# Down sums on VectorE before GpSimd, a gate unit ahead of the down units, and a dense output projection by row tiles

### Which function is being tuned?

```python
q, k, v = (proj(wq), proj(wk), proj(wv))
q = (q @ fq1_w.T + fq1_b) * (q @ fq2_w.T + fq2_b)
k = (k @ fk1_w.T + fk1_b) * (k @ fk2_w.T + fk2_b)
# per chunk of 64 rows: state = cumsum(k.T v), shifted by one chunk
o = q @ state + tril(q @ k.T) @ v                 # q scaled by dk ** -0.5
o = o * rsqrt(mean(o * o) + 1e-5) * norm_w
x = layernorm(x + o @ wo.T)                       # the output projection

xn = (x - mean(x)) / sqrt(var(x) + 1e-8)
s = 127.0 / max(abs(xn))
xq = clip(round(s * xn), -128, 127) / s
p = silu(xq @ sign(W_g).T) * (xq @ sign(W_u).T)   # gate and up, 2048 -> 8192
x = layernorm(x + p @ sign(W_d).T)                # down, 8192 -> 2048
```

### What does the change do?

The 16 O units go. The output projection is computed as 32 dense blocks of 128 rows x 512 columns (`output_block`), each of 16 matmuls with 512 columns, in PSUM banks 0 to 5 in turn. VectorE adds each whole block to the residual rows (`add_rows`); the sums of blocks for wo and for the attention output, the copies by ScalarE and the adds by GpSimd of these units are gone. Norm, quantisation and turning go row tile by row tile, interleaved with the blocks, and the memory plan is new, with wo in 64 KB per partition and the ring slots and `acc` elsewhere. In a D unit VectorE adds its block first and GpSimd adds its copy behind it; VectorE then waits only for the GpSimd adds of the same tile in the part before. The gate unit (q + 1, 0) stands between the last up unit of part q and its first down unit. The last row tile of the output is scaled by VectorE. The core of the diff:

```diff
-for _j in range(4):
-    for _o in range(4):
-        _add("O", NO, (_j, _o))
+_add("G", NG, (0, 0))
 for _q in range(8):
     for _k in range(4):
-        _add("G", NG, (_q, _k))
+        if _k > 0:
+            _add("G", NG, (_q, _k))
         _add("U", NU, (_q, _k))
+    if _q < 7:
+        _add("G", NG, (_q + 1, 0))
     for _o, _j in ([(o, j) for o in range(4) for j in range(4)] if _q < 7 else
                    [(o, j) for o in range(2) for j in range(4)] + [(o, j) for j in range(4) for o in (2, 3)]):
...
-        wo_v = [at(f"wo_s{i}", r, 14336, F16)[:, :].rearrange("p (b d j) -> p b d j", b=7, d=8)
-                for i, r in enumerate((R0, R1, R2, R3))]
+        wo_v = [at(f"wo_s{i}", r, 8192, F16)[:, :].rearrange("p (d o) -> p d o", d=16)
+                for i, r in enumerate((R0, R0 + 16384, R0 + 32768, R2))]
         ofm = at("ofm", R4, 16384, F16)[:, :].rearrange("p (h d t) -> p h d t", h=2, d=16)
-        to_v = at("to_s", R6, 6144, F16)[:, :].rearrange("p (a b d t) -> p a b d t", a=2, b=3, d=8)
-        u_v = at("u_s", R5, 8192, F32)[:, :].rearrange("p (a o) -> p a o", a=4)
-        xqT = at("xqT", R0, 12288, F16)[:, :].rearrange("p (b d t) -> p b d t", b=3, d=8)
-        places = (R1, R1 + 14336, R2, R0)
+        u_v = [at(f"u_s{i}", r, 2048, F32)[:, :] for i, r in enumerate((R0 + 49152, R2 + 16384, R5, R5 + 8192))]
+        xqT = at("xqT", R3 + 16384, 12288, F16)[:, :].rearrange("p (b d t) -> p b d t", b=3, d=8)
+        places = (R5 + 16384, R0, R0 + 43008, R3 + 16384)
         ring = [at(f"ring{i}", r, 7168, BF16) for i, r in enumerate(places)]
         ring_v = [t[:, :].rearrange("p (b d j) -> p b d j", b=7, d=8) for t in ring]
         down_v = [t[:, :].rearrange("p (b d j) -> p b d j", b=7, d=4) for t in ring]
-        X0 = R2 + 14336
-        acc = [at(f"acc{i}", X0 + 8192 * i if i < 4 else R5 + 8192 * (i - 4), 2048, F32) for i in range(8)]
-        praw = at("praw", X0 + 32768, 8192, F16)[:, :].rearrange("p (h d t) -> p h d t", h=2, d=8)
-        pT1 = at("pT1", R0 + 24576, 2048, F16)[:, :].rearrange("p (d t) -> p d t", d=4)
-        pT2 = at("pT2", X0 + 49152, 2048, F16)[:, :].rearrange("p (d t) -> p d t", d=4)
+        acc = [at(f"acc{i}", r, 2048, F32)
+               for i, r in enumerate((R5, R5 + 8192, R2, R2 + 8192, R2 + 16384, R3, R3 + 8192, R0 + 30720))]
+        praw = at("praw", R0 + 14336, 8192, F16)[:, :].rearrange("p (h d t) -> p h d t", h=2, d=8)
+        pT1 = at("pT1", R2 + 24576, 2048, F16)[:, :].rearrange("p (d t) -> p d t", d=4)
+        pT2 = at("pT2", R0 + 38912, 2048, F16)[:, :].rearrange("p (d t) -> p d t", d=4)
...
+        sD = [[at(f"sd{i}{b}", M + 2048 * (2 * i + b), 256, F32) for b in range(2)] for i in range(3)]
...
+                elif v == 0:
+                    e.wait_ge(m_av, 32)
                 else:
-                    e.wait_ge(m_x, NO[3, (1, 1, 2)[v]] + 1)
+                    e.wait_ge(m_op, 28 + (1, 3)[v - 1])
+                    e.wait_ge(m_xq, 5)
                 e.dma_start(out=ring[slot(v)][:, 0:4096], in_=use_rows(v)).then_inc(m_wl[slot(v)], 16)
-            for j in range(4):
-                for o in range(4):
-                    n = NO[j, o]
-                    ua, ub = u_v[:, 2 * (j % 2), :], u_v[:, 2 * (j % 2) + 1, :]
-                    lo, hi = slice(o * 512, o * 512 + 256), slice(o * 512 + 256, o * 512 + 512)
-                    if o == 0:
-                        for h in range(2):
-                            e.wait_ge(m_xr[2 * (j % 2) + h], 16 * (j // 2 + 1))
-                    e.wait_ge(m_s1, n + 1)
-                    e.tensor_tensor(ua[:, lo], sS[0][n % 2][:, :], ua[:, lo], op=ALU.add).then_inc(m_us, 1)
-                    e.wait_ge(m_s7, n + 1)
-                    e.tensor_tensor(ub[:, hi], sS[1][n % 2][:, :], ub[:, hi], op=ALU.add).then_inc(m_us, 1)
-                    e.wait_ge(m_s2, n + 1)
-                    e.tensor_tensor(ua[:, hi], sS[2][n % 2][:, :], ua[:, hi], op=ALU.add).then_inc(m_us, 1)
-                    if (j, o) == (3, 2):
-                        load_ring(0)
-                        load_ring(1)
+            load_ring(0)
+            load_ring(1)
             load_ring(2)
...
                 kind, key = UNITS[n]
                 if kind == "D":
                     q, o, j = key
-                    i = 3 * ROW_OF[n]
                     lo, hi = slice(o * 512, o * 512 + 256), slice(o * 512 + 256, o * 512 + 512)
-                    if (q, o, j) == (0, 0, 0):
-                        e.wait_ge(m_yb, 16 * 8)
                     e.wait_ge(m_s1, n + 1)
-                    e.tensor_tensor(acc[j][:, lo], sS[0][n % 2][:, :], acc[j][:, lo],
+                    e.wait_ge(m_c11, n + 1)
+                    e.tensor_tensor(acc[j][:, lo], sD[0][n % 2][:, :], acc[j][:, lo],
+                                    op=ALU.add).then_inc(m_us, 1)
+                    e.wait_ge(m_s2, n + 1)
+                    e.wait_ge(m_c21, n + 1)
+                    e.tensor_tensor(acc[j][:, hi], sD[2][n % 2][:, :], acc[j][:, hi],
                                     op=ALU.add).then_inc(m_us, 1)
                     e.wait_ge(m_s7, n + 1)
-                    e.tensor_tensor(acc[j + 4][:, hi], sS[1][n % 2][:, :], acc[j + 4][:, hi],
-                                    op=ALU.add).then_inc(m_us, 1)
-                    e.wait_ge(m_s2, n + 1)
-                    e.tensor_tensor(acc[j][:, hi], sS[2][n % 2][:, :], acc[j][:, hi],
+                    e.wait_ge(m_c22, n + 1)
+                    e.tensor_tensor(acc[j + 4][:, hi], sD[1][n % 2][:, :], acc[j + 4][:, hi],
                                     op=ALU.add).then_inc(m_us, 1)
...
+                if n == NG[0, 0]:
+                    e.wait_ge(m_xqt, 12)
...
+            def output_block(L, o):
+                i = 4 * L + o
+                bank = i % 6
+                if o == 0:
+                    if L == 0:
+                        e.wait_ge(m_ofl, 32)
+                    e.wait_ge(m_ov, 25 + L)
+                if L == 0:
+                    e.wait_ge(m_wol[o], 16)
+                if i >= 6:
+                    e.wait_ge(m_oa, i - 5)
+                else:
+                    n = NQ[3, 7, i // 3]
+                    e.wait_ge(m_c11, n + 1)
+                    e.wait_ge(m_c21, n + 1)
+                    e.wait_ge(m_c22, n + 1)
+                    e.wait_ge(*c12_done(n))
+                for d in range(16):
+                    mm = e.matmul(PS[bank][:, :], ofm[:, L % 2, d, (L // 2) * 128:(L // 2 + 1) * 128],
+                                  wo_v[o][:, d, :], start=(d == 0), stop=(d == 15))
+                mm.then_inc(m_op, 1)
...
+            m = PAIR_OF[n]
+            p3(n)
+            output_block(0, 0)
+            turn_outputs(26)
+            scores(27)
+            output_block(0, 1)
+            outputs(27)
+            output_block(0, 2)
             turn_outputs(27)
-            p3(n - 1)
-            p6(n)
-            p2(n)
+            output_block(0, 3)
             features(m, 1)
-            p4(n)
-            p5(n)
+            output_block(1, 0)
             features(m, 0)
-            with_attention(NO[0, 1], 28)
-            n = NO[0, 2]
-            p1(n)
+            output_block(1, 1)
+            scores(28)
+            output_block(1, 2)
+            outputs(28)
+            scores(29)
+            output_block(1, 3)
+            outputs(29)
...
+            for L in range(5, 8):
+                output_block(L, 0)
+                turn_rows(L - 2, 0)
+                turn_rows(L - 2, 1)
+                output_block(L, 1)
+                turn_rows(L - 2, 2)
+                turn_rows(L - 2, 3)
+                output_block(L, 2)
...
+            for n in range(NG[0, 0], NUNIT):
+                kind, key = UNITS[n]
+                if n == NG[0, 0]:
+                    p1(n)
+                    p7(n)
+                    p6(n)
+                    p2(n)
+                    p4(n)
+                    p5(n)
+                elif kind in "GU":
+                    early_last(n)
+                elif n == ND[7, 0, 0]:
+                    e.wait_ge(m_c11, n)
+                    p1(n)
+                    p3(n - 1)
+                    p2(n)
+                    e.wait_ge(m_pt, 16 * 8)
+                    p7(n)
+                    p6(n)
+                    p4(n)
+                    p5(n)
+                else:
+                    if key[1:] == (0, 0):
+                        e.wait_ge(m_pt, 16 * (key[0] + 1))
+                    plain(n)
             p3(NUNIT - 1)
...
+            def copy_free(n, done, i):
+                if n >= 2:
+                    e.wait_ge(done, n - 1)
+                if n >= 2 and UNITS[n - 2][0] == "D":
+                    e.wait_ge(m_us, 3 * ROW_OF[n - 2] + i)
             def copy_s1(n):
...
+            def add_rows(L, o):
+                i = 4 * L + o
+                u = u_v[L % 4][:, o * 512:(o + 1) * 512]
+                if o == 0:
```

(244 more changed lines are left out.)

487 lines of the change are left out of this document (121 added, 366 removed).

### What did one profiled run look like?

One profiled execution on the slowest core, in us unless ns is written; L12 is line 12 of the kernel. 1 busy time (PEld: TensorE's weight loads), 2 busy tenths in 40 slices (PEclk: granted clock), 3 DMA queues, 4 the chain that ended last, 5 costly groups with the idle time before them and its releaser, 6 DMA issues.

```text
span 2753.6 us, 54444 instructions; the slowest of 8 cores (2721.3 to 2753.6 us)
## 1 busy us (share of the span) xinstructions
PE 2411.1 (88%) x17904; PEld 1712.9 (62%) x17904; DVE 1490.0 (54%) x2663; ACT 1170.4 (43%) x2251; POOL 549.2 (20%) x776
## 2 busy tenths in 40 slices
PE   3999999998999999758498998989989798897985
PEld 2888788877887888646345546455454544546443
DVE  3554545455545554456645555555555555555565
ACT  0223223332333333435564555545555454554544
POOL 2220112101210210012102205032140412305022
PEclk8999789999999999989699999999999999999997
DMA  9875754646514221422553453444434344353432
GB/s 167 170 148 122 134 101 101 123 144 126 146 63 154 70 74 60 152 91 109 167 135 67 77 92 62 79 75 78 77 71 84 66 88 73 67 92 62 83 71 123
DMA packets 42332, 278.49 MB, mean 101 GB/s; under 512 B 16688, under 2 KB 16688, under 8 KB 16720
## 3 DMA queue, kind: packets, MB, share of 16 engines
q0 software_dynamic: 19312, 159.66, 33.1%
q1 hardware_dynamic: 22176, 106.96, 11.5%
q10 hardware_dynamic: 576, 8.39, 0.8%
HBM read 389.42 MB, written 53.48 MB: 161 GB/s over the span
## 4 chain that ended last, share of the span: by engine, by line
PE 70%; DVE 11%; issue 8%; POOL 5%; ACT 3%; DMA 3%; DVEq 1%; ACTq 0%; POOLq 0%; SPq 0%
PE ps L624 65%; POOL acc L503 2%; DMA wv_s<-wv 2%; DVE acc L2008 2%; POOL acc L500 1%; DMA x_s<-x 1%; POOL acc L497 1%; ACT ss L1114 1%; DVE sl L1981 1%; DVE praw L1988 1%; PE ps L758 1%; PE ps L743 1%; PE ps L738 1%; DVE x_s L1521 1%; DVE lnc L1824 1%
## 5 line engine op out<-in xcount | busy, mean ns | idle before, releaser
L624 PE MATMUL ps<-ofm,ring 128*128 128x512 f16 x2048 | 471.9, 380 | 23.1 <-DVE praw L1988 15.2
L624 PE MATMUL ps<-x_s,wk_s 128*128 128x256 f16 x3584 | 440.0, 279 | 58.7 <-DMA x_s<-xs 24.4
L624 PE MATMUL ps<-wv_s,x_s 128*128 128x256 f16 x3584 | 443.9, 278 | 13.9 <-DVE wv_s L1498 8.5
L624 PEld LDWEIGHTS ps<-x_s,wk_s 128*128 128x128 f16 x3584 | 354.1, 100 | 116.3 <-issue 65.6
L1371 ACT ACTIVATE ring<-ring 128x1024 bf16<-128x1024 bf16 x384 | 398.5, 1048 | 0.0
L624 PE MATMUL ps<-ring,praw 128*128 128x256 bf16 x2048 | 293.5, 277 | 118.3 <-DVE acc L2008 60.6
L624 PEld LDWEIGHTS ps<-wv_s,x_s 128*128 128x128 f16 x3584 | 354.1, 100 | 66.6 <-issue 16.5
L624 PEld LDWEIGHTS ps<-ofm,ring 128*128 128x128 bf16 x2048 | 198.2, 98 | 271.3 <-issue 42.4
L624 PE MATMUL ps<-xqT,ring 128*128 128x512 f16 x1536 | 352.4, 379 | 0.0
L2008 DVE SCALAR_TENSOR_TENSOR acc<-ps,acc 128x256 f32<-128x256 f32 x512 | 206.8, 421 | 235.7 <-PE ps L624 119.0
L1100 ACT ACTIVATE ss<-ps 128x256 f32<-128x256 f32 x288 | 110.0, 382 | 510.4 <-PE ps L624 510.3
(11 more groups left out here) (167 smaller groups left out, 2834.0 us busy)
## 6 DMA issues: line engine op xcount, KB each, us to landing
x_s<-x SPq DMA_DIRECT2D x24, 2048.0 KB, 13.2
ring<-wg POOLq DMA_DIRECT2D x32, 1024.0 KB, 8.4
ring<-wu POOLq DMA_DIRECT2D x32, 1024.0 KB, 8.4
ring<-wd POOLq DMA_DIRECT2D x32, 1024.0 KB, 8.4
x_s<-xs POOLq DMA_DIRECT2D x8, 2048.0 KB, 21.0
x<-x_s SPq DMA_DIRECT2D x8, 2048.0 KB, 10.4
wk_s<-wk POOLq DMA_DIRECT2D x8, 1024.0 KB, 7.5
wv_s<-wv POOLq DMA_DIRECT2D x4, 2048.0 KB, 12.4
```

What stands on the lines that cost most here:

```text
L624: mm = e.matmul(PS[bank][:, 0:width], lt, rt, start=(first and dt == 0), stop=(last and dt == depth - 1), skip_group_check=True)
```

### What were the times without the change?

| what | value |
|---|---|
| median of 3 runs | 2762.72 us |
| profiled execution, its own time | 2755.11 us |
| its span, slowest core (core 3) | 2753.6 us |
| spans of the 8 cores | 2721.3 to 2753.6 us |
| PE busy (matmul) | 2411.1 us, 88% |
| DVE busy | 1490.0 us, 54% |
| ACT busy | 1170.4 us, 43% |
| POOL busy | 549.2 us, 20% |
| mean granted TensorE clock, cores 0 to 7 | 0.954 to 0.969 |
| share of the chain that ended last | PE 70%, DVE 11%, issue 8%, POOL 5%, ACT 3%, DMA 3% |

### Did it help?

Run time went down by 7.5%.

The changed kernel took 2545.82 us (median of 4 runs, 2544.08 to 2562.37) against 2759.85 us for the kernel before (now the median of 4 runs); the ratio is 0.925, with a 95% interval of 0.919 to 0.932. In a later session the same kernel gave 0.925 (0.916 to 0.935). By the first ratio that is 207 us less, where the prediction had 85. Comparisons leave out executions in which the cores of one die ran slower than the others.

The account below looks back on a forecast made before the run. The prediction took TensorE to bound the kernel in both changed stages. Its terms, 40 + 8 - 11 + 40 + 20, summed to 97 us, of which 85 us were kept, giving 2678 us, with a range of 2640 to 2722 us.

Parts of the forecast that it names:

- the two places: Output projection and feed-forward network: the stages where TensorE's standing time was to be won back.
- The order of the adders: Feed-forward down units: VectorE frees the banks first, giving back two thirds of TensorE's 60.6 us of waits, 40 us.
- The gate unit: Feed-forward, ahead of first down units: covers seven of eight waits, 24 us, 20 counted as part becomes ring-weight waits.
- The output projection: Dense blocks: 40 us of waits and 8 us at the stage's end gained, 11 us lost to more TensorE work.
- The waits: Output projection: 53 us for copies and sums nearly go; some return for rows, banks or wo loads; 40 counted.
- The end of the stage: Output projection's end: norm, maximum and quantisation stay serial, but for one row tile, not two; 8 of 17 us gained.
- 11 us of extra work: Output projection: 512 matmuls with 512 columns replace 896 with 256; TensorE works 6 to 16 us more, 11 taken.
- a lower clock under denser work: Whole kernel: with waits coming back elsewhere, the reason for keeping 85 us of the 97 us summed.
- The reserve of 12 us: Whole kernel: 97 us summed, 85 kept, for waits that come back elsewhere and a lower clock.
- row tiles in series: Rival: VectorE/ScalarE chain in series with each block; with late adds, over 100 us new waits, 2785 us; slower: 0.04.
- late adds by GpSimd that hold the copy buffers: Rival: with the serial row tiles, gives TensorE over 100 us of new waits, kernel near 2785 us; chance of slower 0.04.

### Why was the prediction wrong in its size?

The direction and the two places were right; the time of 2545.82 us was 132 us below the forecast, since 85 us were forecast and 207 to 214 came (by the ratio, and by the difference of the medians). The steps:

**The order of the adders, counted as 40 us, gave 66 to 76.** The forecast took two thirds of the 60.6 us that TensorE waited for the down sums. With VectorE ahead of GpSimd as the only change to the kernel before (and what it needs: own buffers for the copies, and the last part's statistics one unit later), the feed-forward stretch fell by 66.2 us, from 1380.4 to 1314.2 us; with GpSimd put ahead again in the changed kernel it rose by 75.7 us. This is the main cause of the measured outcome, the largest single part of the 193.6 us by which the eight cores' mean span fell from 2733.6 to 2540.0 us. The chain in a down unit before was copy by ScalarE, add by GpSimd (0.73 us), add by VectorE (0.42 us), then the bank for TensorE; the add by GpSimd has no claim on the bank, and taken out of that chain it costs TensorE nothing. There was no reason to discount the wait: with the order alone changed, 60.8 us became 1.2. Even so the gain of that kernel was 66 and not 76 us; 13.5 us of new waits for ScalarE's copies at the end of the kernel stand against it, where the kernel before had 6.7 us and the changed kernel has 1.5.

**A stop of TensorE costs more than the idle time that stands beside it.** This was not in the sum at all. Eight matmuls with 256 columns that follow one another take 0.875 us (0.109 each), but a single one is listed with 0.273 us: the last one before a stop must run out, and the profile counts that as busy. In the kernel before, 8 matmuls started at 1468.92 and the next at 1470.25, with 0.29 us of idle: 1.33 us for 0.875 us of work, so the stop cost 0.455, not 0.29. The difference, 0.165 us, is what the Trainium skill, "TensorE: Matmul & The Clock Gate", section "Single matmul latency", gives as the constant of a lone matmul at the fast clock (166 ns); the trace agrees. The 0.455 us are measured from start to start; how they divide into idle and run-out rests on the profile's ends of matmuls, which are modelled.
Over the whole feed-forward stretch of core 7 the listed waits fell by 99.4 us and by 115 places; 115 times 0.165 us is 19.0, which makes 118.4 us, and the stretch fell by 119.0. The listed busy time of the same 7168 matmuls fell by 22.7 us (1217.74 to 1195.05), so the run-outs are most of it; the granted clock also rose, from 0.98 to 0.99, and how much of the 22.7 us is the clock's is not shown. By this count the 60.6 us in 89 places were worth 60.6 + 14.7 = 75 us. It is a rule of thumb: for the kernel with the order alone changed the same sum gives 75 us on its slowest core (TensorE's listed waits are 62.8 us and 73 places fewer there than before), and the stretch fell by 65.

**The moved weight sums were not priced.** The forecast named 40 us for the order and 20 for the gate unit and passed over the third edit of the down units: VectorE forms the next weights' sums one unit earlier. Undone alone it cost 26.1 us.

**Nor was the end of the kernel.** With all three edits of the down units undone (the order, the early sums, the gate unit), the last part's down units and what follows still took 91.8 us in place of 109.7. The later statistics of the sums, own columns for each row tile and the last row tile scaled by VectorE are among what that kernel kept; which of them gave the 17.9 us stays open. Ahead of that piece the same kernel was 6.7 us slower than before.

**The gate unit, counted as 20 us, was near.** Undone alone it cost 17.4 us: seven of eight waits of 3.5 us are covered, and part of them turned into waits for ring weights, as had been said. The number is in part luck: these waits (14.9 us in 7 places) were more than the 4 us that the forecast left for them, and 11 us of waits for the gated product (15.5 to 4.4 us), which it had not named, went as well.

**The output projection, counted as 40 + 8 - 11 = 37 us, gave 59.4 us, or 66.1 us from the last V matmul on.** Two of its terms were off.
The waits were discounted from 53.3 to 40 us for replacements, and these came to 7.2 us (2.6 for the load of wo, 4.6 for normalised rows).
The end of the stage, counted as 8 us, gave 9: from the last wo matmul to the first gate matmul it was 30.3 us before and 21.3 after (start to start, means of eight cores).
But the dense blocks were charged 11 us of extra work, and the busy time of TensorE fell. The windows of core 7, before and after, from the last V matmul to the first gate matmul (length, busy time and count by engine, granted clock, DMA share, GB/s):

```profile
1120.30:1354.90 234.60, 150.30 (x1242) 122.23 (x1241) 143.40 (x271) 107.86 (x199) 37.15 (x51) 0.82 0.37 127
```

```profile
1130.40:1298.90 168.50, 142.03 (x859) 74.53 (x856) 111.25 (x209) 89.93 (x152) 1.65 (x3) 0.94 0.48 150
```

In an undisturbed stream eight matmuls with 256 columns start in 0.875 us and 16 with 512 columns in 3.45 us (from 1384.85 to 1388.30 us after), 0.1094 and 0.2156 us each. At that pace the work of wo is 98.0 us before (896 matmuls) and 110.4 us after (512), 12.4 us more, yet the busy time fell by 8.3 us: about 21 us came back. The matmuls of wo alone were listed with 124.9 us before and 116.1 after. The granted clock rose from 0.82 to 0.94. What a low clock cost is seen, for one, behind a long wait before:

```profile
1220.40 1.78 PE L624 MATMUL ps<-wo_s,to_s 128*128 128x256 f16 x8 [3.81 <-ACT ss L1100]
1221.97 1.92 PE L624 MATMUL ps<-wo_s,ofm 128*128 128x256 f16 x8
1223.68 2.04 PE L624 MATMUL ps<-wo_s,to_s 128*128 128x256 f16 x16
1225.56 1.04 PE L624 MATMUL ps<-wo_s,ofm 128*128 128x256 f16 x8
```

After 3.81 us of standing, eight matmuls take 1.57 us from start to start, and the next eight 1.71, in place of 0.87. The granted clock of these two stretches was 0.54 and 0.50: the level of 1.2 GHz in place of 2.4. So this wait of 3.8 us cost about 1.5 us more in the 16 matmuls behind it. How the 21 us divide between the clock and the run-outs of fewer stops was not measured. The forecast had this the wrong way round: it kept a reserve for "a lower clock under denser work", and the mean granted clock of the cores rose from 0.954 to 0.969 before to 0.971 to 0.985 after.

**The reserve of 12 us** (97 counted, 85 forecast) pointed the wrong way for the same reason. The rivals of the prediction, row tiles in series and late adds by GpSimd that hold the copy buffers, did not come in the changed kernel: ScalarE waited 40.1 us for the first of GpSimd's adds in the feed-forward stretch, but TensorE waited only 2.1 and 1.5 us for the copies of down units.

### What carries over to other kernels?

When two engines add to the same tile and one of them reads PSUM, let that one go first: the other can trail in a buffer of its own (here worth 66 us alone and 76 us with the rest in place). Price each stop of TensorE at its idle time plus the run-out of the last matmul (0.165 us here), and for waits of several microseconds add the slow matmuls behind them; don't discount a wait for replacements that no row names. Go through the diff edit by edit and give each a term, also one that only moves four instructions by one unit, or that changes what happens once at the end of the kernel.

### What did the runs show of the hardware?

GpSimd's add of 128 x 256 f32 takes 0.72 us, but 1.17 to 1.25 us where VectorE forms a sum of two tiles in SBUF at the same time, and one of VectorE's sums is slowed too (1.21 us in place of 0.68). In the changed kernel GpSimd and VectorE:

```profile
1450.20 1.25 POOL L497 TENSOR_TENSOR acc<-sd,acc 128x256 f32<-128x256 f32 x1
1451.41 0.72 POOL L501 TENSOR_TENSOR acc<-sd,acc 128x256 f32<-128x256 f32 x1
```

```profile
1450.18 0.68 DVE L1834 TENSOR_TENSOR ring<-ring 128x1024 bf16<-128x1024 bf16 x1
...
1453.88 1.21 DVE L1840 TENSOR_TENSOR ring<-ring 128x1024 bf16<-128x1024 bf16 x1
```

GpSimd's add at 1450.20 runs against the weight sum at 1450.18 and takes 1.25 us; the one at 1451.41 has no such neighbour and takes 0.72. Since it is off the path now, GpSimd's busy time could grow from 332 to 376 us in the feed-forward stretch, while TensorE's waits for the copies that it frees were 3.6 us. That GpSimd contends with VectorE's instructions that have two inputs in SBUF is stated by the Trainium skill, "GPSIMD Engine Reference", section "Specifications"; the trace agrees.
